# Loading a graph's two index arrays once, in pieces of 112, 15 and 1 rows, ahead of two sorts

**Profiler page.** The page is one execution under the profiler, slowest core; times in us unless marked ns, Lnnn a source line. Parts: engine busy times, 40 slices in busy tenths (PEclk is TensorE's granted clock), DMA queues, the critical chain, the costliest instruction groups (busy, mean ns, idle before and its releaser), DMA issues. The chain is left out here.

```text
span 4641.3 us, 74032 instructions
## 1 busy us (share of the span) xinstructions
PE 3255.6 (70%) x14810; PEld 2314.8 (50%) x14898; DVE 3260.6 (70%) x11038; ACT 2262.4 (49%) x8991; POOL 2854.2 (61%) x2739
## 2 busy tenths in 40 slices
PE   1577875987826777745777774677773668888886
PEld 0366664665624555524555553444542346666664
DVE  5887775866646666674777765678876368887886
ACT  0355554665623334344666664343333445665565
POOL 0277776777757777724777760777771076666632
PEclk9955555567656666667667677666666779888889
DMA  1000000000024444424555551444442286666641
GB/s 53 1 2 2 2 2 12 14 8 13 12 57 128 128 130 133 129 33 127 141 140 147 140 112 58 124 132 127 128 126 26 96 238 195 199 198 191 195 114 64
DMA packets 237673, 449.61 MB, mean 97 GB/s; under 512 B 82056, under 2 KB 134182, under 8 KB 236902
## 3 DMA queue, kind: packets, MB, share of 16 engines
q0 software_dynamic: 130816, 317.16, 26.4%
q1 hardware_dynamic: 106544, 128.90, 8.7%
HBM read 416.04 MB, written 29.80 MB: 96 GB/s over the span
## 5 line engine op out<-in xcount | busy, mean ns | idle before, releaser
L1554 POOL DMA_INDIRECT rows.4<-feats,by_dst_other.1 x464 | 509.4, 1098 | 459.9 <-issue 443.7
L1554 POOL DMA_INDIRECT rows.2<-feats,by_dst_other.1 x464 | 491.8, 1060 | 270.7 <-issue 135.4
L1554 POOL DMA_INDIRECT rows.3<-feats,by_src_other.1 x448 | 480.4, 1072 | 257.3 <-issue 132.6
L1554 POOL DMA_INDIRECT rows.1<-feats,by_dst_other.1 x464 | 490.7, 1058 | 177.8 <-issue 133.5
L963 POOL DMA_INDIRECT by_dst_records<-r_rec.1,r_idx.1 x448 | 443.2, 989 | 161.1 <-issue 127.8
L963 POOL DMA_INDIRECT by_src_records<-r_rec.2,r_idx.2 x416 | 412.5, 991 | 143.8 <-issue 104.7
L1774 ACT ACTIVATE rows.4<-rows.4,xres.1 128x65 f32<-128x65 f32 x1856 | 448.0, 335 | 0.9
L1685 PE MATMUL m_p.4<-rows.4,xres.1 128*128 128x264 f32 x1044 | 337.1, 454 | 101.8 <-DVE rows.4 L1923 67.4
L1666 PE MATMUL m_p.3<-rows.3,m_oh.3 128*128 128x260 f32 x896 | 390.9, 586 | 23.9 <-DVE rows.3 L1923 23.1
L1774 ACT ACTIVATE rows.2<-rows.2,e_prob.2 128x33 f32<-128x33 f32 x1856 | 397.9, 315 | 0.0
L1685 PE MATMUL m_p.1<-rows.1,m_oh.1 128*128 128x260 f32 x522 | 262.6, 607 | 31.4 <-issue 17.6
(11 more groups left out here) (750 smaller groups left out, 8584.5 us busy)
## 6 DMA issues: line engine op xcount, KB each, us to landing
e_line.1<-by_dst_own_row SPq DMA_DIRECT2D x29, 512.0 KB, 4.1
e_line.2<-by_dst_own_row SPq DMA_DIRECT2D x29, 512.0 KB, 4.5
e_line.4<-by_dst_own_row SPq DMA_DIRECT2D x58, 256.0 KB, 5.0
e_line.3<-by_src_own_row SPq DMA_DIRECT2D x28, 512.0 KB, 3.9
xres.1<-by_dst_masks SPq DMA_DIRECT2D x232, 48.0 KB
e_mask.2<-by_dst_masks SPq DMA_DIRECT2D x29, 320.0 KB
rows.1<-feats,by_dst_other.1 POOLq DMA_INDIRECT x464
rows.2<-feats,by_dst_other.1 POOLq DMA_INDIRECT x464
```

What stands on the lines that cost most here:

```text
L1554: pool.indirect_dma_start(out=rows[:, s % RING, :], out_offset=None, in_=feats, in_offset=bass.IndirectOffsetOnAxis(ap=g.other[:, s:s + 1] ...
```

**Starting point.**

| | us |
|---|---|
| median of 3 runs | 4658.92 |
| lowest and highest of them | 4655.89, 4863.28 |
| profiled execution, its own time | 4643.1 |
| its span in the trace | 4641.3 |
| POOL busy | 2854.2 (61%) |
| PE busy | 3255.6 (70%) |
| DVE busy | 3260.6 (70%) |
| ACT busy | 2262.4 (49%) |

**Reference program.**

```
h = relu(layernorm(x)); x = x + L0(h, [src; dst])            # softmax over edges with the same dst
h = relu(layernorm(x)); x = x + L1(h, [src; dst])
h = relu(layernorm(x)); x = x + L2(h, edge_weight, edge_row=src, edge_col=dst)
h = relu(layernorm(x)); x = x + L3(h, [src; dst])            # two convolutions, joined, projected
# in each layer:
e     = leaky_relu(score_a[src] + score_b[dst])
alpha = exp(e - m[dst]) / segment_sum(exp(e - m[dst]), dst)
out   = segment_sum(alpha[:, :, None] * h[src], dst)
```

**Modification.** The two buffers `k_to` (dst) and `k_from` (src) take the place of four: `k_key.1` and `k_other.2` become `k_to`, `k_other.1` and `k_key.2` become `k_from`. So three arrays are loaded instead of five. Each comes in three DMAs, of 112 rows, 15 rows and the last row of 293 words, nine DMAs in place of ten, and each array has a semaphore of its own. The first two blocks become one: DVE itself waits for `k_to` ahead of the key parts of `by_dst`, for `k_from` ahead of that graph's record, and for the weight ahead of the last copy of all. The wait of SP for all loads goes. The edge columns of the second graph's other end are now padded with 4095, where 0 stood. `read_sorted` gets a signal of its own in place of the shared `sort_loaded`.

```diff
-        with ExitStack() as c2, nc.Block() as block:
-            n_loads = sum(4 + (2 if s[3] is not None else 0) for s in sorts)
...
-                for g in graphs:
-                    dve.memset(g.k_key[:, :], PAD_KEY)
-                    if g.k_w is not None:
-                        dve.memset(g.k_w[:, :], 0.0)
-                    dve.memset(g.k_other[:, :], 0).then_inc(init.sem, 1)
...
-                sp.wait_ge(init.sem, init.at(G))
-                for g, key_in, other_in, w_in in sorts:
-                    loads = [(g.k_key[:, 0:EC], key_in), (g.k_other[:, 0:EC], other_in)]
-                    if w_in is not None:
-                        loads.append((g.k_w[:, 0:EC], w_in))
-                    for dst, src in loads:
-                        sp.dma_start(dst[0:FULL, :], src[0:FULL * EC].rearrange("(p c) -> p c", c=EC)).then_inc(ld.sem, 16)
-                        sp.dma_start(dst[FULL:FULL + 1, 0:REST], src[FULL * EC:E].rearrange("(p c) -> p c", p=1)).then_inc(ld.sem, 16)
-                sp.wait_ge(init.sem, init.at(3 * G))
-                for g, blank in zip(graphs, blanks):
-                    sp.dma_start(g.records.rearrange("(c q) f -> c q f", q=4 * P), blank[:, :, :]).then_inc(lds.sem, 16)
-                sp.wait_ge(ld.sem, ld.at(16 * n_loads))
...
+        first.k_key, first.k_other, second.k_key, second.k_other = to, came, came[:, 0:second.cols], to[:, 0:second.cols]
+        ld = [sig(f"sort_loaded{j}") for j in range(3)]
...
+                dve.memset(to[:, :], PAD_KEY).then_inc(init.sem, 1)
+                dve.memset(came[:, :], PAD_KEY).then_inc(init.sem, 1)
+                dve.memset(second.k_w[:, :], 0.0).then_inc(init.sem, 1)
...
+                dve.wait_ge(loops.sem, loops.at(2))
+                dve.wait_ge(ld[0].sem, ld[0].at(48))
+                key_parts(first)
+                dve.wait_ge(ld[1].sem, ld[1].at(48))
+                record(first)
+                key_parts(second)
+                record(second)
...
+                EVEN = FULL // 16 * 16
+                for j, (dst, given) in enumerate(((to, sorts[0][1]), (came, sorts[0][2]), (second.k_w, sorts[1][3]))):
+                    sp.wait_ge(init.sem, init.at(j + 1))
+                    sp.dma_start(dst[0:EVEN, 0:EC], given[0:EVEN * EC].rearrange("(p c) -> p c", c=EC)).then_inc(ld[j].sem, 16)
+                    sp.dma_start(dst[EVEN:FULL, 0:EC], given[EVEN * EC:FULL * EC].rearrange("(p c) -> p c", c=EC)).then_inc(ld[j].sem, 16)
+                    sp.dma_start(dst[FULL:FULL + 1, 0:REST], given[FULL * EC:E].rearrange("(p c) -> p c", p=1)).then_inc(ld[j].sem, 16)
+                sp.wait_ge(init.sem, init.at(7))
+                for g, blank in zip(graphs, blanks):
+                    sp.dma_start(g.records.rearrange("(c q) f -> c q f", q=4 * P), blank[:, :, :]).then_inc(lds.sem, 16)
```

More of the change, by code:

```diff
@@ L236, in sort_edges @@
             g.records = nc.dram_tensor(f"{g.name}_records", [SLOTS * P, 4], F32, kind="Internal").ap()
-            g.k_key = sb("k_key", [P, COLS], I32, c)
             g.k_i = sb("k_i", [P, COLS], I32, c)
@@ L242, in sort_edges @@
             g.k_rec = sb("k_rec", [P, COLS, 4], F32, c)
-            g.k_other = sb("k_other", [P, COLS], I32, c)
             g.k_w = sb("k_w", [P, COLS], F32, c) if w_in is not None else None
@@ L246, in sort_edges @@
             g.k_table = sb("k_table", [P, 2, B + 1, T], F32, c)
-        ld, lds, prep = sig("sort_loaded"), sig("sort_stored"), sig("sort_prepared")
-        init = sig("sort_init")
+        lds, prep = sig("sort_stored"), sig("sort_prepared")
+        init, loops = sig("sort_init"), sig("sort_loops")
+        first, second = graphs
+        assert first.loop_cols and not second.loop_cols and first.cols >= second.cols
+        to = sb("k_to", [P, first.cols], I32, c)
+        came = sb("k_from", [P, first.cols], I32, c)
@@ L251, in sort_edges @@
+        first.k_key, first.k_other, second.k_key, second.k_other = to, came, came[:, 0:second.cols], to[:, 0:second.cols]
+        ld = [sig(f"sort_loaded{j}") for j in range(3)]
         blanks = [sb("k_blank", [g.rows, 4 * P, 4], F32, c) for g in graphs]
         with ExitStack() as c2, nc.Block() as block:
-            n_loads = sum(4 + (2 if s[3] is not None else 0) for s in sorts)
-            @block.vector
-            def _(dve):
-                for g in graphs:
-                    dve.memset(g.k_key[:, :], PAD_KEY)
-                    if g.k_w is not None:
-                        dve.memset(g.k_w[:, :], 0.0)
-                    dve.memset(g.k_other[:, :], 0).then_inc(init.sem, 1)
[L262 to L267, removed]
@@ L284, in _ @@
[L284 to L296, removed]
             @block.vector
@@ L304, in link, with key_parts @@
                     dve.wait_ge(prep.sem, prep.at(n[0]))
-                for g in graphs:
+                def key_parts(g):
                     COLS = g.cols
-                    link(dve.tensor_copy(g.k_f[:, :], g.k_key[:, :]))
+                    link(dve.tensor_copy(g.k_f[:, :], g.k_key[:, 0:COLS]))
                     if g.loop_cols:
@@ L313, in _, with record @@
                         link(dve.tensor_scalar(g.k_f[:, :], g.k_f[:, :], float(PAD_KEY), None, ALU.min))
-                        link(dve.tensor_copy(g.k_key[:, :], g.k_f[:, :]))
-                    link(dve.tensor_scalar(g.k_i[:, :], g.k_key[:, :], P - 1, None, ALU.bitwise_and))
+                        link(dve.tensor_copy(g.k_key[:, 0:COLS], g.k_f[:, :]))
+                    link(dve.tensor_scalar(g.k_i[:, :], g.k_key[:, 0:COLS], P - 1, None, ALU.bitwise_and))
                     link(dve.tensor_copy(g.k_lo[:, 0:COLS], g.k_i[:, :]))
-                    link(dve.tensor_scalar(g.k_i[:, :], g.k_key[:, :], 7, None, ALU.logical_shift_right))
+                    link(dve.tensor_scalar(g.k_i[:, :], g.k_key[:, 0:COLS], 7, None, ALU.logical_shift_right))
                     link(dve.tensor_copy(g.k_hi[:, 0:COLS], g.k_i[:, :]))
                     link(dve.tensor_scalar(g.k_far[:, :], g.k_hi[:, 0:COLS], float(T), FAR, ALU.is_ge, ALU.mult))
-                    link(dve.tensor_copy(g.k_rec[:, :, 0], g.k_other[:, :]))
+                    dve.memset(g.k_lo[:, COLS:COLS + 2 * B], 0.0)
+                    link(dve.memset(g.k_hi[:, COLS:COLS + 2 * B], 0.0))
+                def record(g):
+                    COLS = g.cols
+                    link(dve.tensor_copy(g.k_rec[:, :, 0], g.k_other[:, 0:COLS]))
                     link(dve.tensor_copy(g.k_rec[:, :, 1], g.k_lo[:, 0:COLS]))
-                    link(dve.tensor_copy(g.k_rec[:, :, 2], g.k_key[:, :]))
+                    link(dve.tensor_copy(g.k_rec[:, :, 2], g.k_key[:, 0:COLS]))
                     if g.k_w is not None:
+                        dve.wait_ge(ld[2].sem, ld[2].at(48))
                         link(dve.tensor_copy(g.k_rec[:, :, 3], g.k_w[:, :]))
@@ L326, in _ @@
                         link(dve.memset(g.k_rec[:, :, 3], 0.0))
-                    link(dve.memset(g.k_lo[:, COLS:COLS + 2 * B], 0.0))
-                    link(dve.memset(g.k_hi[:, COLS:COLS + 2 * B], 0.0))
-                prep.base += n[0]
+                dve.memset(to[:, :], PAD_KEY).then_inc(init.sem, 1)
+                dve.memset(came[:, :], PAD_KEY).then_inc(init.sem, 1)
+                dve.memset(second.k_w[:, :], 0.0).then_inc(init.sem, 1)
+                for blank in blanks:
+                    dve.memset(blank[:, :, :], 0.0).then_inc(init.sem, 1)
@@ new lines, in _ @@
+                dve.wait_ge(init.sem, init.at(5))
+                for blank in blanks:
+                    dve.memset(blank[:, :, 1:2], -1.0).then_inc(init.sem, 1)
+                dve.wait_ge(loops.sem, loops.at(2))
[5 more added lines that the diff above has]
+                record(second)
+                prep.base += n[0]
+            @block.sync
@@ new lines, in _ @@
+            def _(sp):
+                EVEN = FULL // 16 * 16
[7 more added lines that the diff above has]
+                    sp.dma_start(g.records.rearrange("(c q) f -> c q f", q=4 * P), blank[:, :, :]).then_inc(lds.sem, 16)
@@ L333, in sort_edges, with _ @@
+            @block.gpsimd
+            def _(pool):
+                pool.wait_ge(init.sem, init.at(2))
+                pool.iota(to[:, EC:EC + T], [[P, T]], base=0, channel_multiplier=1).then_inc(loops.sem, 1)
+                pool.iota(came[:, EC:EC + T], [[P, T]], base=0, channel_multiplier=1).then_inc(loops.sem, 1)
+        init.base += 7
+        loops.base += 2
+        for j in range(3):
+            ld[j].base += 48
+        lds.base += 16 * G
         hist = {g: Histogram(nc, sig, sb, ps, c, g, C, B, T) for g in graphs}
-        first, second = graphs
@@ L335, in sort_edges @@
-        assert first.cols >= second.cols
         with nc.Block() as block:
@@ L985, in read_sorted @@
     W = 4 * P
-    prep, ld, tr = sig("sort_prepared"), sig("sort_loaded"), sig("sort_turned")
+    prep, ld, tr = sig("sort_prepared"), sig("lines_loaded"), sig("sort_turned")
```

2 lines of the change are left out of this document (removed).

**Outcome.** Run time went down by 0.95%.

| | kernel before | changed kernel |
|---|---|---|
| median of 6 runs each | 4657.41 us | 4606.81 us |
| profiled execution, its own time | 4643.1 us | 4606.72 us |
| its span | 4641.3 us | 4604.9 us |

The ratio is 0.9905, with a 95% interval of 0.9894 to 0.9916. Of 4657.41 us that is 44.2 us less, 39 to 49 with the interval. The two medians by themselves lie 50.6 us apart, a quotient of 0.9891, which is outside the interval; the text goes by the ratio. The forecast was 43.1 us and 4616 us, the range 4597 to 4640. Two runs of before, one at 4863.28 us here and one at 6575.59 us beside the experiments, lay far above the rest in a slower state and are in no ratio.

A forecast was written before the change was run, and what follows sets the result against it. DVE idles 43.4 us at the head, waiting for SP's loads, each of 127 rows on one DMA engine; the histogram's opening moves from 71.32 to 28.2, so 4658.9 - 43.1 = 4615.8 us, range 4597 to 4640.

The forecast's parts named there:

- One DMA engine for 127 rows, behind x's last 53: Head loads: each 127-row load runs on one engine at 24 GB/s, queued behind x's 53 rows until 13.6 us.
- the 8.72 of the sum: Head loads before the change: 8.72 us for each pair of loads on one engine, five pairs from 13.6 to 57.2 us.
- 112 rows on all engines, 15 on fifteen: Head loads after the change: 112 rows take 0.48 us over 16 engines, 15 rows 0.07 us over 15.
- The last byte at 14.2 us: Head: k_to's last byte passes at 13.6 + 0.48 + 0.14 = 14.2 us.
- 1.07 us from there to DVE: Head: from k_to's last byte to DVE's start 1.07 us, ends 0.5 and 1.7; DVE begins at 15.3 us.
- The 2.0 us of landing: Head: by the skill's fixed DMA cost of 2.0 us, k_to would land at 16.2 us and the gain be 42.2 us.
- Covered waits: Head: k_from lands about 16 us, needed at 19.8; weight 0.6 later, needed about 26; blanks' stores end by 35.
- Rival 1: Head loads: pieces go one after the other at 1.8 us each; gain 38.6 us, 4620.3 us; chance 0.07.
- Rival 2: Head loads: the 112 rows stay on one engine, 8.72 us an array; gain 29.1 us, 4629.8 us; chance 0.03.
- Rival 3: Layer 3: shifted clock stretches give it layer 2's slower matmuls, 700 us become 759; 4675 us in all; chance 0.03.
- rival 4: Layer 3: the same shift helps, 462 matmuls per 100 us throughout; some 19 us more gain, 4597 us; chance 0.04.
- the 18 us to each side: Layer 3: its two clock paces lie 37 us apart over 700 us, noise of about 18 us to each side.

The follow-up runs named there:

- pieces_only: Kernel before with each of its five arrays loaded in 112, 15 and 1 rows, SP's wait kept; histogram opened at 31.52 us, median 4614.11 us, ratio 0.9914.
- rows_113: Changed kernel with pieces of 113, 14 and 1 rows in place of 112, 15 and 1; histogram opened at 37.89 us, median 4621.54 us, ratio 0.9934.
- x_behind: Changed kernel with the load of x issued behind the nine other loads; histogram opened at 23.96 us, median 4607.26 us, ratio 0.9908.
- once_127: Changed kernel with 127 and 1 rows in place of 112, 15 and 1; histogram opened at 40.43 us, median 4621.62 us, ratio 0.9929.
- own_waits: Kernel before in one block, five loads of 127 and 1 rows, DVE waiting for each array by itself; histogram opened at 59.64 us, median 4635.64 us, ratio 0.997.
- delayed: Changed kernel with 24 memsets of a scratch tile on DVE ahead of the histogram; histogram opened at 82.63 us, median 4659.6 us, ratio 1.0016.

**Why the prediction was right, point by point.**

- *One DMA engine for 127 rows, behind x's last 53.* Shown by `pieces_only`, `rows_113` and the packet counts, and the place behind x by `x_behind`. An array takes 8.3 to 8.5 us in `once_127`, and in `own_waits` 8.85 to 8.90 for three of them and 8.35 for the last; the 8.72 of the sum lies between. Why they differ was not tried.
- *112 rows on all engines, 15 on fifteen.* Shown by `pieces_only` and the packet counts.
- *The last byte at 14.2 us, and 1.07 us from there to DVE.* Both terms were off, in opposite directions. The rates show when x's rows give way to the array's: a packet of 1 KB is 20 GB/s in a slice of 0.05 us and 26 in one of 0.04, a row of 1664 bytes is 33 or 42. Before, from 12 to 14 us, and the changed kernel, from 13.4 to 15 us, each in 40 slices:

```profile
GB/s 20 20 41 20 20 20 20 20 20 41 20 20 20 20 20 41 20 20 20 20 20 20 41 20 20 20 20 33 33 0 33 33 33 0 33 33 0 33 33 33
GB/s 150 234 125 109 67 26 42 26 67 26 0 26 26 26 26 26 26 42 0 42 0 42 42 0 42 0 42 0 42 42 0 234 246 205 42 0 42 42 0 246
```

In the kernel before, x's last row is through at some 13.35 us, and not at the 13.6 that I read; in the changed kernel it is 14.1. In the traces x ends at 13.3 to 13.5 us wherever the load behind it sits on its engine alone (before, `own_waits`, `once_127`, `rows_113`), and at 14.0 to 14.3 wherever the other fifteen engines move pieces of 112 rows at the same time (`pieces_only`, `delayed` and the three traces of the changed kernel). That this traffic slows x's last rows is argued from the contrast. k_to needs the 0.6 us of the sum behind it, so its last byte passes at 14.7 us in the first trace, 0.5 later than forecast. From there to the first cast it is 0.8 us and not 1.07; in the kernel before it was 0.98 with the change of block in it, and 1.16 in `pieces_only`. The two errors cancel by half, and that part of the hit (28.2 against 28.35 to 28.57) is luck. The 2.0 us of landing that the prediction weighs beside it would have put the cast at 16.7, and it came at 15.54.
- *Covered waits.* k_from, the weight and the blanks' stores cost nothing, as the rows without idle time show. The stores ended at 30 us, with 35 as the forecast bound.
- *Rivals 1 and 2.* Rival 1 falls with SP's issues: 0.25 to 0.42 us each after the first. Rival 2, an array on one engine, is what `rows_113` and `once_127` make; its opening of 42.2 us was measured there as 37.9 and 40.4.
- *Where the noise is.* Here the argument was wrong, though the number held. I put it into layer 3, from 462 matmuls in a slice of 100 us at a clock of 0.95 and 439 at 0.86, and built rivals 3 and 4 on it. Layer 3's clock does differ between executions, and its time hardly does. Its matmuls from 3800 to 4450 us, in the changed kernel (length, busy us and count on PE, granted clock, DMA share, GB/s):

```profile
3800.00:4450.00 650.00, 553.55 (x2953) 0.88 0.68 193
```

and in its second trace:

```profile
3800.00:4450.00 650.00, 529.46 (x2950) 0.94 0.67 192
```

PE is busy 24 us less at the higher clock, and gets through the same number of matmuls. From first to last gather, layer 3 takes 763.5 and 763.1 us in these traces, 764.1 in the kernel before. The two slices that I compared differ because a slice of 100 us cuts the rhythm of the layer's steps at different points; in the changed kernel the slice at 3800 has 438 matmuls at 0.86 and that at 4300 has 464 at 0.87:

```profile
3800.00:3900.00 100.00, 83.97 (x438) 63.40 (x437) 79.83 (x177) 62.24 (x258) 64.56 (x59) 0.86 0.70 200
4300.00:4400.00 100.00, 86.56 (x464) 65.82 (x463) 77.89 (x176) 55.71 (x230) 63.47 (x59) 0.87 0.69 198
```

The granted clock from 3800 to 4400 us is 0.87 to 0.90 in seven of the twelve traces and 0.94 in four; layer 3 takes 764.2 us in the mean of the seven and 763.0 in that of the four. So the 19 us of rival 4 and the 18 us to each side had no ground. Rival 3 supposed layer 2's clock, 0.63, and no trace comes near it, so its 4675 us were not tested. It was not empty: PE is busy 85% of this stretch at 0.88, and in proportion it would be busy throughout at 0.75 (an estimate), so 0.63 would cost time. What no run shows is that the shift could bring such a clock about. The scatter between executions arises in layers 0 and 1 more than in layer 3 (630.7 to 639.2 and 631.9 to 637.9 us from first to last gather, against 762.3 to 765.3). I had called them steady, from the counts of 73 and 74 in 100 us, but a count of 74 can't show 1%. The stretch from the opening to the first gather varies as well, from 1296.5 to 1303.2 us. What makes these stages vary was not tried and stays open.
- *The size.* 43.1 us against 42.97 at the opening, and 39 to 49 us by the ratio (4657.41 times 0.9905 is 4613.2). The median of 4606.81 lies 9 us under the forecast, which is within the noise of the runs. The whole time alone could not have told the forecast from a gain of 40 or 48 us; the opening could.

**What to carry to other kernels.**

A DMA issued from SP with 53, 113 or 127 rows, all prime, runs on one DMA engine here. Cut such rows into a part that 16 divides and a rest of at most 16 rows before anything else is tried, and look for 24 GB/s in the DMA activity. A rest of 14 and one of 15 rows used 14 and 15 engines. Ask next what stands ahead on that engine, and issue first what is needed first. Before a clock is priced from two slices, compare the same stretch in two executions at different clocks.

**What was not expected of the hardware.**

- DVE beside GpSimd's memsets: a cast of 128x448 took 1.77 us and a tensor_scalar 2.05, against 0.38 or 0.39 for either with GpSimd idle. The tensor_tensor after them took its usual 0.63, but by its start at 10.83 us GpSimd had ended, at 10.55, so it says nothing on the contest.
- A DMA behind a queued load of 127 rows holds SP for up to 8.7 us, also in `once_127` (8.25), while SP issues nine small pieces in 4.1 us. What holds it no run shows.
- A chain in which each memset of 128x2048 is waited for takes 2.26 us for each, 0.50 more than the memset's 1.76.
